# Two graph-attention layers: one head in four turned by VectorE in 32 by 32 squares and placed through DRAM

**Profile.** How to read it: one execution, slowest core, us unless ns; L and a number is a source line. 1 busy time by engine, 2 the same in 40 slices (tenths; PEclk the granted TensorE clock), 3 DMA queues, 4 the chain that set the end, 5 groups by cost and what they waited for, 6 DMA issues and landing times.

```text
span 2438.9 us, 52577 instructions
## 1 busy us (share of the span) xinstructions
PE 2336.6 (96%) x15168; PEld 1681.8 (69%) x15168; DVE 1923.3 (79%) x4968; ACT 1978.6 (81%) x4648; POOL 1564.8 (64%) x2014
## 2 busy tenths in 40 slices
PE   6999999999999999996799999999999999999997
PEld 4677677676677676773567777776776777767775
DVE  4888888888888888876578787877888787887876
ACT  4888888888888888885588887888878888788875
POOL 6333443433434443412599998899988999899986
PEclk9999999999999999998899999999999999999999
DMA  5444444544544445433344244533544244433432
GB/s 158 109 115 112 126 111 129 132 111 109 132 112 117 120 111 135 125 83 108 95 122 110 63 123 109 135 78 83 135 109 130 59 108 119 125 104 69 124 79 66
DMA packets 168810, 268.24 MB, mean 110 GB/s; under 512 B 26192, under 2 KB 78416, under 8 KB 168528
## 3 DMA queue, kind: packets, MB, share of 16 engines
q1 hardware_dynamic: 168528, 264.87, 41.7%
HBM read 88.61 MB, written 25.17 MB: 47 GB/s over the span
## 4 chain that ended last, share of the span: by engine, by line
PE 45%; ACT 3%; issue 2%; POOL 2%; DVE 1%; SPq 0%; DMA 0%; DVEq 0%; ACTq 0%; POOLq 0%
PE m_ps L822 16%; PE t_ps L925 14%; PE o_ps L877 7%; PE s_ps L908 6%; ACT probs L618 1%; PE m_ps L860 1%; PE m_ps L838 1%; POOL halves L495 1%; POOL halves L500 1%; PE m_ps L833 1%; ACT h L537 0%; DVE pt L788 0%; ACT pt L606 0%; ACT at_hi L549 0%; SPq L372 0%
## 5 line engine op out<-in xcount | busy, mean ns | idle before, releaser
L806 DVE CUSTOM_DVE_ANT_0 masked<-s_ps,bias 128x512 f32<-128x512 f32 x1536 | 1050.2, 686 | 281.9 <-PE s_ps L908 241.1
L618 ACT ACTIVATE probs<-masked,neg_max 128x512 f32<-128x512 f32 x1536 | 1105.4, 720 | 180.4 <-DVE neg_max L806 167.3
L925 PEld LDWEIGHTS t_ps<-ident,probs 128*128 128x128 f32 x6144 | 723.7, 141 | 506.6 <-ACT probs L618 309.1
L925 PE MATMUL t_ps<-ident,probs 128*128 128x128 f32 x6144 | 953.7, 277 | 40.1 <-ACT probs L618 24.9
L606 ACT ACTIVATE pt<-t_ps 128x512 f32<-128x512 f32 x896 | 531.8, 594 | 194.7 <-PE t_ps L925 184.1
L908 PE MATMUL s_ps<-qk_stack 96*128 96x512 f32 x1536 | 666.3, 434 | 8.0 <-DVE neg_max L806 8.0
L495 POOL TENSOR_TENSOR halves<-masked 128x256 f32<-128x256 f32 x768 | 547.1, 733 | 93.0 <-DVE neg_max L806 75.5
L788 DVE COPY pt<-t_ps 128x512 f32<-128x512 f32 x640 | 438.3, 685 | 89.0 <-PE t_ps L925 87.8
L500 POOL TENSOR_TENSOR halves<-halves 128x512 f32<-128x512 f32 (+2 forms) x576 | 475.7, 826 | 45.2
L877 PE MATMUL o_ps<-pt,v_sb 128*32 128x512 f32 x3072 | 407.9, 604 | 1.7 <-issue 1.7
L486 POOL TENSOR_TENSOR x<-x,update 128x512 f32<-128x512 f32 x48 | 61.7, 1286 | 526.6 <-DVE update L757 526.6
(11 more groups left out here) (76 smaller groups left out, 2845.0 us busy)
## 6 DMA issues: line engine op xcount, KB each, us to landing
qk_stack<-qk_parts SPq DMA_DIRECT2D x1152, 128.0 KB, 2.4
bias<-in_adj_dram SPq DMA_DIRECT2D x32, 1024.0 KB, 8.2
x_next<-in_x_dram SPq DMA_DIRECT2D x64, 192.0 KB, 3.1
x<-in_x_dram SPq DMA_DIRECT2D x64, 192.0 KB, 3.0
between_dram<-x SPq DMA_DIRECT2D x64, 192.0 KB, 2.1
x_next<-between_dram SPq DMA_DIRECT2D x64, 192.0 KB, 3.3
x<-between_dram SPq DMA_DIRECT2D x64, 192.0 KB, 3.1
out_dram<-x SPq DMA_DIRECT2D x64, 192.0 KB, 4.0
```

The lines of the kernel that those rows point to most:

```text
L618: nc.scalar.activation(probs[:, n % 4, :], masked[:, n % 4, :], ACT.Exp, bias=neg_max[:, g.slot(), u, t:t + 1], scale=-1.0, accum_out=sums ...
L806: nc.vector.tensor_tensor_reduce(out=masked[:, n % 4, :], in0=s_ps[:, n % 2, :], in1=bias[:, g.slot(), t, :], scale=negate, scalar=BIG, op ...
L925: last = nc.tensor.transpose(t_ps[:, n % T_BANKS, c * P:(c + 1) * P], probs[:, n % 4, c * P:(c + 1) * P], ident[:])
```

**Starting point.**

| what | value |
|---|---|
| time, median of 3 runs | 2441.2 us (2439.71 to 2441.24) |
| the profiled execution, its time | 2440.71 us |
| its span | 2438.9 us |
| TensorE busy | 2336.6 us, 96% |
| VectorE busy | 1923.3 us, 79% |
| ScalarE busy | 1978.6 us, 81% |
| GpSimd busy | 1564.8 us, 64% |
| queue of the transfers | 264.87 MB, 41.7% of the 16 DMA engines' span |
| load of one adjacency matrix, 1,024 KB | 8.2 us from issue to landing |
| TensorE in the chain of waits | 45% of the span, 14% on the transposes of the tiles |

**Task.**

```python
h = relu(layernorm(x))
q, k, v = heads(h @ Wq + bq), heads(h @ Wk + bk), heads(h @ Wv + bv)
scores = q @ k.T * scale + bias(adj)          # per graph and head: 512 x 512
probs = softmax(scores)
out = probs @ v                               # per head: 512 x 32
x = x + out                                   # layer 1: x + out @ Wo.T + bo
```

**Change tried.** The first head of every group (`squares`) is no longer turned by TensorE. VectorE transposes its tiles straight from `probs`, each 32 by 32 block by itself. When the four tiles are done, `leave` writes them (1 MB) to DRAM, and `place` reads them back with four transfers that bring each block to its place. `weigh` waits for these four transfers and reads the first head from `placed`. The tiles that remain with TensorE are shared anew between ScalarE and VectorE: 24 of 48 to ScalarE in layer 0 (24 before) and 27 in layer 1 (32 before); 12 and 9 to VectorE, which has 12 squares besides. The side tasks are spread anew (not shown). `pt` keeps its size, with other uses of its slots.

```diff
-ACT_COPIES = (lambda n: n % 2 == 0, lambda n: n % 3 != 2)
+def turner(layer, n):
+    m = n % GT - T
+    if m < 0:
+        return "squares"
+    return "act" if (m % 3 != 2 if layer == 0 else m % 4 != 3) else "dve"
+TURNED = {way: [[n for n in range(STEPS) if turner(layer, n) == way] for layer in range(2)]
+          for way in ("act", "dve", "squares")}
+BY_PE = [n for n in range(STEPS) if n % GT >= T]
+SQ = P // 4
+SQUARES, PLACED = 4, 5
+def pt_slot(g, grp, j):
+    return (0 if j == 1 else j) + (g.group_slot(grp) if j == 1 else 0)
...
+    sq_dram = nc.dram_tensor(f"squares_dram_{layer}", (P, T * N), F32, kind="Internal").ap()
+        squares = pt[:, SQUARES].rearrange("p c (t b q) -> p c t b q", t=T, q=SQ)
+        placed = pt[:, PLACED].rearrange("p a (t c q) -> p a t c q", t=T, q=SQ)
...
+            def leave(g, grp):
+                sp.wait_ge(squared, g.count(G * T, T * (grp + 1)))
+                for b in range(4):
+                    wait(sp, at_place[b], g.count(G * 16, 16 * grp))
+                sp.dma_start(sq_dram[:], pt[:, SQUARES].rearrange("p b r -> p (b r)")).then_inc(left, 16)
+            def place(g, grp):
+                sp.wait_ge(left, g.count(G * 16, 16 * (grp + 1)))
+                wait(sp, weighed, g.count(G * T, T * grp))
+                for b in range(4):
+                    sp.dma_start(pt[b * SQ:(b + 1) * SQ, PLACED],
+                                 sq_dram.rearrange("(a k) (b r) -> k b a r", a=4, b=4)[:, b]).then_inc(at_place[b], 16)
...
                     stack(g, 1)
+                    leave(g, 0)
                 if first and done.exists():
                     store_x(done)
                 if g.exists():
+                    place(g, 0)
                     if first:
                         load_x(g)
                     stack(g, 2)
+                    leave(g, 1)
+                    place(g, 1)
                 if g.next().exists():
                     stack(g.next(), 0)
+                if g.exists():
+                    leave(g, 2)
+                    place(g, 2)
...
+                    elif at and at[1] in tiles_of["squares"]:
+                        of, n = at
+                        grp, t = n // GT, n % T
+                        dve.wait_ge(probs_done, of.count(STEPS, n + 1))
+                        if t == 0:
+                            wait(dve, left, of.count(G * 16, grp * 16))
+                        nc.vector.transpose(squares[:, :, t].rearrange("p b c q -> p c b q"),
+                                            probs[:, n % 4, :].rearrange("p (c b k) -> p c b k", c=T, k=SQ)
+                                            ).then_inc(squared, 1)
...
-                    pe.wait_ge(act_copied, g.count(len(tiles_of[True]), copies(True, GT * (grp + 1))))
-                    pe.wait_ge(dve_copied, g.count(len(tiles_of[False]), copies(False, GT * (grp + 1))))
+                    for sem_of, way in ((act_copied, "act"), (dve_copied, "dve")):
+                        pe.wait_ge(sem_of, g.count(len(tiles_of[way]), among(tiles_of[way], GT * (grp + 1))))
+                    for b in range(4):
+                        pe.wait_ge(at_place[b], g.count(G * 16, (grp + 1) * 16))
...
+                    by = placed[:, :, :, c, :].rearrange("p a t q -> p t a q") if j == 0 else pt[:, pt_slot(g, grp, j), c, :]
                     last = nc.tensor.matmul(o_ps[j * HD:(j + 1) * HD, :], v_sb[:, g.c % V_SLOTS, c, u * HD:(u + 1) * HD],
-                                            pt[:, u % PT_SLOTS, c, :], start=c == 0, stop=c == T - 1)
+                                            by, start=c == 0, stop=c == T - 1)
...
-                    if at:
+                    if at and at[1] in BY_PE:
                         of, n = at
```

More of the change, by code:

```diff
@@ L121, in side_tasks @@
         add("qk", 3, 0, 0, 0, (3, 3, 3))
[L122 to L126, removed]
+        add("value", 2, 0, 1, 3, (3, 2, 2, 2))
+        add("value", 3, 0, 0, 10, (3, 3, 3))
+        add("turn_out", 2, -1, 1, 13, (1,))
+        add("qk", 4, 0, 2, 14, (3, 3, 3))
+        add("qk", 5, 0, 0, 17, (4, 5))
         add("turn_h", 0, 1, 1, 19, (1,))
@@ L132, in side_tasks @@
         add("turn_out", 0, 0, 1, 29, (1,))
[L133 to L136, removed]
+        add("value", 0, 1, 2, 31, (3, 3, 3))
+        add("qk", 1, 1, 0, 34, (5, 0, 4))
+        add("value", 1, 1, 1, 38, (3, 0, 3, 0, 3))
+        add("qk", 2, 1, 2, 44, (3, 2, 2, 2))
         add("turn_out", 1, 0, 0, 45, (1,))
@@ L139, in side_tasks @@
         add("qk", 3, 0, 0, 0, (3, 3, 3))
[L140 to L149, removed]
+        add("value", 0, 0, 1, 4, (5, 4))
+        add("value", 1, 0, 0, 6, (5, 0, 4))
+        add("value", 2, 0, 1, 10, (4, 5))
+        add("value", 3, 0, 0, 12, (3, 3, 3))
+        add("turn_out", 2, -1, 2, 13, (1,))
+        add("qk", 4, 0, 1, 15, (5, 0, 4))
+        add("turn_a", 0, -1, 2, 16, (1,))
+        add("qk", 5, 0, 0, 18, (5, 0, 4))
+        add("turn_a", 1, -1, 2, 19, (1,))
+        add("turn_a", 2, -1, 1, 20, (1,))
+        add("turn_a", 3, -1, 2, 22, (1,))
         add("turn_h", 0, 1, 0, 23, (1,))
-        add("turn_a", 3, -1, 2, 24, (1,))
-        add("turn_h", 1, 1, 1, 25, (1,))
+        add("turn_h", 1, 1, 1, 24, (1,))
         add("turn_h", 2, 1, 0, 26, (1,))
-        add("project", 0, -1, 2, 27, (4, 5))
+        add("project", 0, -1, 2, 26, (4, 5))
         add("turn_h", 3, 1, 1, 28, (1,))
         add("turn_out", 0, 0, 0, 29, (1,))
[L157 to L163, removed]
+        add("project", 1, -1, 2, 30, (5, 4))
+        add("qk", 0, 1, 0, 32, (4, 5))
+        add("qk", 1, 1, 1, 34, (4, 0, 5))
+        add("project", 2, -1, 0, 38, (5, 0, 4))
+        add("qk", 2, 1, 1, 42, (3, 2, 2, 2))
+        add("turn_out", 1, 0, 0, 45, (1,))
+        add("project", 3, -1, 2, 46, (5, 4))
     tasks.sort()
@@ L189, in layer_pass, with among @@
     CONSTS_IN = 4 if first else 2
[L190 to L196, removed]
+    def among(tiles, n):
+        return n // STEPS * len(tiles) + sum(m < n % STEPS for m in tiles)
+    tiles_of = {way: both[layer] for way, both in TURNED.items()}
+    sq_dram = nc.dram_tensor(f"squares_dram_{layer}", (P, T * N), F32, kind="Internal").ap()
     ctx = ExitStack()
@@ L264, in layer_pass @@
         act_copied, dve_copied, weighed = (sem(n) for n in ("act_copied", "dve_copied", "weighed"))
+        squared, left, at_place = sem("squared"), sem("left"), [sem(f"at_place{b}") for b in range(4)]
         out_copied, rsum_done = sem("out_copied"), sem("rsum_done")
@@ L321, in free_slot, with turned_out_of @@
         def free_slot(eng, graph, u):
-            wait(eng, weighed, graph.count(G * T, T * ((u - PT_SLOTS) // GH + 1)))
+            grp, j = u // GH, u % GH
+            wait(eng, weighed, graph.count(G * T, T * (grp - 1 if j == 1 else grp)))
+        def turned_out_of(eng, graph, n):
+            if n % STEPS in BY_PE:
+                wait(eng, turned, graph.count(len(BY_PE), among(BY_PE, n + 1)))
+            else:
+                wait(eng, squared, graph.count(G * T, among(tiles_of["squares"], n + 1)))
         def walk(eng, head, job):
@@ L599, in job @@
                     at = tile_of(step, g, LAG_TURN)
-                    if at and by_act(at[1]):
+                    if at and at[1] in tiles_of["act"]:
                         of, n = at
                         u, t = n // T, n % T
-                        act.wait_ge(turned, of.count(STEPS, n + 1))
+                        act.wait_ge(turned, of.count(len(BY_PE), among(BY_PE, n + 1)))
                         free_slot(act, of, u)
-                        nc.scalar.activation(pt[:, u % PT_SLOTS, :, t * P:(t + 1) * P],
-                                             t_ps[:, n % T_BANKS, :].rearrange("p (c q) -> p c q", c=T),
+                        nc.scalar.activation(pt[:, pt_slot(of, u // GH, u % GH), :, t * P:(t + 1) * P],
+                                             t_ps[:, among(BY_PE, n) % T_BANKS, :].rearrange("p (c q) -> p c q", c=T),
                                              ACT.Copy).then_inc(act_copied, 1)
@@ L613, in job @@
                         act.wait_ge(masked_done, g.count(STEPS, n + 1))
-                        wait(act, turned, g.count(STEPS, n - 3))
+                        turned_out_of(act, g, n - 4)
                         if n == 0 and g.prev().exists():
@@ L781, in job @@
                     at = tile_of(step, g, LAG_DVE_COPY)
-                    if at and not by_act(at[1]):
+                    if at and at[1] in tiles_of["dve"]:
                         of, n = at
                         u, t = n // T, n % T
-                        dve.wait_ge(turned, of.count(STEPS, n + 1))
+                        dve.wait_ge(turned, of.count(len(BY_PE), among(BY_PE, n + 1)))
                         free_slot(dve, of, u)
-                        nc.vector.tensor_copy(pt[:, u % PT_SLOTS, :, t * P:(t + 1) * P],
-                                              t_ps[:, n % T_BANKS, :].rearrange("p (c q) -> p c q", c=T)
```

(12 more changed lines are left out.)

**Outcome.** Run time went up by 9.7%.

| | before | after |
|---|---|---|
| median time, 4 runs each | 2440.45 us | 2679.34 us (2669.95 to 2682.51) |
| ratio, 95% interval | | 1.0971 (1.0949 to 1.0994) |
| profiled execution: time, span | 2440.71, 2438.9 us | 2669.95, 2668.2 us |
| TensorE: busy; idle (span less busy) | 2336.6; 102.3 us | 2308.7; 359.5 us |
| mean granted clock of TensorE | 0.992 | 0.936 |

The change made the kernel 9.7% slower. The last row is worked out from the starts of ScalarE's copies of the outputs: from the first group of graph 1 to the first group of graph 16, divided by 15. Layer 0 lost 10.6 us a graph, layer 1 4.3 us.

A forecast was written before the change was run, and what follows sets the result against it. The prediction took TensorE to bound both layers. From 2441 us it subtracted 150 us (80 in layer 0, 70 in layer 1) and added 75 us for waits (50 and 25), giving 2366 us, between 2290 and 2450.

The forecast's parts named there:

- 2291 us before the waits: Whole kernel: 2441 us less the 150 us gained, 80 in layer 0 and 70 in layer 1, before waits are added.
- 75 us for the waits: Round trip through DRAM: about 50 us for group 0 of layer 0 plus 25 us for late loads in layer 1.
- TensorE bounds both layers, so about two thirds of what it is freed of, 150 us, shorten the time: Both layers: TensorE 96% and 98% busy, so the lighter load saves 80 us in layer 0 and 70 in layer 1.
- the limit that the prediction saw there for GpSimd: Layer 1: GpSimd's 1013 us would entirely fill a window shortened by the whole 119 us.
- A quarter of the transposes is 238 us: TensorE: 6,144 transposes occupy 953.7 us, so one tile in four frees about 238 us, half in each layer.
- VectorE's squares cost 55 us in all, off the path, and only in layer 1: VectorE: loses 304 of 640 copies, gains 384 squares priced like the 685 ns copy; about 55 us more, in layer 1.
- Group 0 of layer 0 waits behind the stores, 3 us a graph, 50 us in all: Layer 0, issuing queue: group 0's loads stand behind the previous graph's stores, about 3 us late, about 50 us over 16 graphs.
- Groups 1 and 2 have time to spare, and layer 1 loses 25 us: Round trip: groups 1 and 2 have time to spare; 25 us are allowed for late loads in layer 1.
- The rival for a slower kernel: DMA near three quarters full, everything 8 us late: Both layers: way out and back take 8 us each, stacks slip, 256 us back, about 2545 us; chance of slower 0.18.

**Why the prediction was wrong.**

The prediction said 2366 us, 2290 to 2450, and faster with a chance of 0.76; the kernel took 2679.34 us. The main cause is the wait for the round trip through DRAM, set by the order of the transfers on the one queue: with the transfers left out the kernel took 2454.77 us, with all transfers made but not waited for 2478.74 us, and with the same transfers only issued in another order 2487.11 us. The sum erred about as much in the gain: it had 2291 us before the waits, 164 us less than the 2454.77, and 75 us for the waits where the trip cost 224.6.

- **TensorE bounds both layers, so about two thirds of what it is freed of, 150 us, shorten the time.** This step failed. It rested on shares of 96% and 98%, averages over windows. With the round trip and VectorE's squares both left out, TensorE's quarter of the transposes gone, the kernel took 2386.29 us: 55 us less than before, nearly all in layer 1 (73.88 us a graph instead of 77.30), next to nothing in layer 0 (68.70 instead of 68.86). In layer 1 of that run GpSimd was busy 990 of 1050 us, so the limit that the prediction saw there for GpSimd is borne out. Why layer 0 gives nothing was not isolated.
- **A quarter of the transposes is 238 us.** The mis-sized term. 953.7 us, of which 238 is a quarter, is the sum of records whose ends overlap the next instruction. TensorE's timeline of the kernel before (start, duration) records the four transposes of a tile as 0.60 us, but the next matmul starts 0.36 us after them:

```profile
656.30 0.60 PE L925 MATMUL t_ps<-ident,probs 128*128 128x128 f32 x4
656.66 0.49 PE L822 MATMUL m_ps<-ht_hi,wk_hi 128*128 128x512 f32 x1
656.98 0.39 PE L822 MATMUL m_ps<-ht_lo,wk_hi 128*128 128x512 f32 x1
657.22 0.39 PE L822 MATMUL m_ps<-ht_hi,wk_lo 128*128 128x512 f32 x1
657.45 0.39 PE L908 MATMUL s_ps<-qk_stack 96*128 96x512 f32 x1
```

That next matmul starts its own follower after 0.32 us, while the two behind it take 0.24 and 0.23, so a tile moves what stands behind it by about 0.45 us. Over all gapless stretches of that trace the medians give 0.44 us, so 384 tiles are worth about 170 us, an estimate, not 238. The Trainium skill, on the page TensorE: Matmul & The Clock Gate, in the section Back-to-back issue gap, gives about 81 ns for each matmul of 128 columns in a stream; the f32 transposes here take 0.44 us for four, 110 ns each, a third more, and the measured distance counts.
- **VectorE's squares cost 55 us in all, off the path, and only in layer 1.** Their busy time was forecast well (702 ns each against the copy's 685). Their place was not: they come four in a row at each group's head, and there VectorE sets the pace. A step with a square, a mask and a statistic lasts 1.68 us, over the mean step of the kernel before in layer 0, 68.86 / 48 = 1.43 us. With the round trip away, leaving the squares out as well took the kernel from 2454.77 to 2386.29 us: 68.5 us, 2.7 us a graph in layer 0 and 1.3 in layer 1. The Trainium skill, on the page Vector Engine (DVE) Microarchitecture Reference, in the section The reshape front-end and per-opcode configuration, says that the 32 by 32 transpose keeps up one element per cycle and lane; with the 0.96 GHz of the page VectorE: DVE Perf Modes, section Specifications, 512 elements would take an estimated 533 ns. The trace has 0.62 us from a square's start to the next instruction's, 16% more.
- **Group 0 of layer 0 waits behind the stores, 3 us a graph, 50 us in all.** The mechanism was right, and it is the largest single one; its size was not: the 16 stops there add to 95 us. The prediction let the loads land about 5.7 us after the first was issued; in the graph looked at they were issued from 768.46 us on and ended TensorE's wait at 776.67, 8.2 us later, so the stop was 5.9 us. Over all 96 round trips the last of the four loads landed 7.4 us (median) after the first was issued. Behind the stop TensorE ran at 0.50 of its clock for about 6 us, which the sum did not hold at all. Moving the four loads ahead of the stores in layer 0 took the kernel to 2571.11 us, 108 us less, and layer 0 took 72.41 us a graph instead of 79.43.
- **Groups 1 and 2 have time to spare, and layer 1 loses 25 us.** This failed for group 2 and for layer 1; group 1 of layer 0 had no stop. The way out of group 2 stood behind the twelve transfers of the next stack, which keep the issuing engine for about 7.7 us, and the loads came 2.0 to 3.5 us late in 15 of the 16 graphs of layer 0, 37 us in all. In layer 1 the stops alone added to 94 us. With the ways out of groups 0 and 2 issued ahead of the stacks as well the kernel took 2487.11 us, another 84 us less.
- **The rival for a slower kernel: DMA near three quarters full, everything 8 us late.** The direction came true and the cause given for it did not. The way out took 4.6 us and each load 5.3 us (medians), not 8. The DMA engines were busy 64.8% of the span; at 70.3%, with the loads made but not waited for, the kernel took only 24 us more than with no round trip.

The sum as it should have stood: about 170 us of TensorE's time, of which 55 us shorten the kernel; 68 us back for the squares, so 2454 us; 24 us for the traffic and about 200 us for the waits and the clock behind them. Against the run without the trip TensorE's idle time in the profile is 168.3 us longer, and its busy time, for the same matmuls at a lower clock, 50.0 us.

What stays open: why layer 0 gains nothing when both the trip and the squares are away. In 1000 us of layer 0 TensorE then stood idle 53.9 us instead of 8.5, and its waits for ScalarE's exponentials there grew from 7.7 to 48.5 us (60 to 1100 us), so the freed time went into waiting. This fits a chain from scores over VectorE and ScalarE that takes the pace, but no run took that chain apart.

**What to carry to other kernels.**

The time a group of instructions gives back is at most its count times the distance by which one moves the starts behind it in a full stretch, not its busy time; and it counts only in the steps in which that engine ends last, so work moved in a lump to another engine is to be priced step by step. A new transfer that an in-order engine waits for is to be followed through its issuing queue, with every wait and every issue that stands ahead of it: there the order cost 192 us, the bytes 24. After a stop of some microseconds add the stretch that TensorE runs at its lower clock.

**What the runs showed of the hardware.**

- A stop of TensorE of 5.9 us was followed by about 6 us at a granted clock of 0.50 (1.2 GHz), with the weighing at 1.93 us instead of 1.06; over the whole kernel the mean clock fell from 0.992 to 0.936, and was 0.977 with the transfers reordered.
- Twelve transfers of 128 KB in a row hold the issuing engine for 7.63 us or more, 0.64 us each, while one transfer of 1 MB out holds it for 0.46 us in the median. In one graph of layer 0 such a list held a way out, whose squares were ready, back by 7.4 us. The Trainium skill, on the page DMA: Bandwidth & Descriptors, in the section Issuing engines are not separate DMA queues, calls the time to initiate a transfer usually small beside the transfer; here 0.64 us of issue stand beside 2.4 us to landing in the kernel before, and twelve in a row are longer than the landing of 1 MB (4.6 us).
- Nearly doubling the transferred bytes (264.87 to 466.23 MB) left the pace of layer 0 unchanged at 71.38 us a graph, in one run, when the weighing did not wait for them.
